# Four reorderings of projection work, and score products on GpSimd summed by ScalarE, in a transformer layer on eight cores

## The edit

1. The first NI = 4 blocks of the first strip are projected together, weight piece by weight piece (`proj_first`); their x pieces are all fed first.
2. The last two strips are run block by block, both strips in turn (`strip_of`, `block_of`); statistics, norm, transposes and stores of a block follow its own last slot, and the sums of the last two blocks go to tiles of their own.
3. Units below 96 use six PSUM banks instead of four, and where a slot has at most two pieces to split, VectorE makes them after its first background item.
4. The gamma tiles have 2 buffers instead of 4, ScalarE takes them ahead of its score sums, and the loads of constants and stores of attention output stand later in SyncE's order.
5. The products of every fourth run of scores are made by GpSimd into SBUF, and ScalarE sums them there. The plan counts them as free for VectorE.

```diff
+def strip_of(u):
+    return u // 8 if u < NM else NSTRIP - 2 + (u - NM) % 2      # NM = NU - 16
+def block_of(u):
+    return u % 8 if u < NM else (u - NM) // 2
+def last_slot(tb):
+    return NSLOT - 16 + 2 * tb + 1
     for q in range(4):
-        per.setdefault(-1, []).append(("X", 0, 0, q))
+        for tb in range(NI):
+            per.setdefault(-1, []).append(("X", 0, tb, q))
...
-BG = ([("sc", st, i, (0.62 if by_act(i) else C_SC) * RUNS[i][4] + 0.3) ...
+BG = ([("sc", st, i, 0.0 if by_act(i) else C_SC * RUNS[i][4] + 0.3) ...
...
-GB = 4
+GB = 2
+AB = 4
...
-        return u % 6 if u >= NL0 else u % 4
+        return u % 6 if u >= NL0 or u < 96 else u % 4
...
+        def proj_first():
+            for j in range(16):
+                need_piece(W_IDX[(0, j)])
+                for tb in range(NI):
+                    need_piece(X_IDX[(0, tb, j // 4)])
+                    e.matmul(bank_of(tb), xs_ap(tb, 0, j), w_ap(j, 0), start=(j == 0), stop=False)
+                    e.matmul(bank_of(tb), xs_ap(tb, 0, j), w_ap(j, 1), start=False, stop=False)
+                    m = e.matmul(bank_of(tb), xs_ap(tb, 1, j), w_ap(j, 0), start=False, stop=(j == 15))
...
-            i = v - (NSLOT - 8) - 5
-            if i in (0, 2, 4, 6):
-                tr_x2(i // 2, SUM)
-            i = v - (NSLOT - 8) - 3
-            if i in (0, 2, 4, 6):
-                tr_x2(i // 2, RAW)
+            for i in range(4):
+                if v == last_slot(2 * i + 1) + (4 if i < 3 else 3):
+                    tr_x2(i, SUM)
+            for i in range(4):
+                if v == last_slot(2 * i + 1) + 2:
+                    tr_x2(i, RAW)
...
     # VectorE, a slot
-            if u is not None:
-                for k in FEEDS[u]:
+            late = [] if u is None else FEEDS[u]
+            if len(late) > 2 or late and PLAN[v]["bg"][0] == PLAN[v]["bg"][1]:
+                for k in late:
                     low(k)
+                late = []
...
                 for b in range(*PLAN[v]["bg"]):
+                    if b == PLAN[v]["bg"][0] + 1 or b + 1 == PLAN[v]["bg"][1]:
+                        for k in late:
+                            low(k)
+                        late = []
-                    if kind == "sc":
+                    if kind == "sc" and (st, i) not in RD:
                         score(st, i)
...
     # ScalarE, a slot
+            for g in GAM.get(v, []):
+                ...
             for b in (range(*PLAN[v]["bg"]) if v < NSLOT else ()):
                 ...
                 elif kind == "sc" and (st, i) in RD:
                     run_sum(st, i)
-            for g in GAM.get(v, []):
-                ...
...
     # GpSimd
+        def products(st, i):
+            gi, b0, si, t0, n = RUNS[i]
+            r = st * NG + gi
+            e.wait_ge(dv_q, 8 * st + 8)
+            e.wait_ge(kv_ld[r % KVN], KV_CNT[r])
+            if RD[(st, i)] >= 1:
+                e.wait_ge(ac_rd, RD[(st, i)])
+            e.tensor_tensor(ap(gam, 1024, [[1, 512 * n]]), ap(ab[st % 2], t0 * 512, [[1, 512 * n]]),
+                            ap(kv, (r % KVN) * KVB * 512 + b0 * 512, [[1, 512 * n]]), ALU.mult).then_inc(po_pr, 1)
...
+                while todo and todo[0][0] * NR + todo[0][1] < runs_before(r):
+                    products(*todo.pop(0))
                 if r >= KVN:
                     b = r - KVN
                     if b < 4 * NG:
-                        e.wait_ge(dv_s, (b // NG) * NR + GR[b % NG + 1])
+                        n = (b // NG) * NR + GR[b % NG + 1]
+                        e.wait_ge(dv_s, runs_dve(n))
+                        if runs_pool(n):
+                            e.wait_ge(po_pr, runs_pool(n))
```

More of the change, by code:

```diff
@@ L126 @@
 US_MM = 0.216
+NI = 4
+NM = NU - 16
+def strip_of(u):
+    return u // 8 if u < NM else NSTRIP - 2 + (u - NM) % 2
+def block_of(u):
+    return u % 8 if u < NM else (u - NM) // 2
 def unit(u):
-    return STRIPS[u // 8] + (u % 8,)
+    return STRIPS[strip_of(u)] + (block_of(u),)
+def last_slot(tb):
+    return NSLOT - 16 + 2 * tb + 1
 S_OF = {(s[0], s[1], s[3]): i for i, s in enumerate(STRIPS)}
@@ L150 @@
 for _u in range(NU):
-    _S = _u // 8
-    if _u % 8 == 7 and LASTW[_S]:
+    _S = strip_of(_u)
+    if block_of(_u) == 7 and LASTW[_S]:
         PU[_u] = ("w", CB[_S] + len(STRIPS[_S][2]))
@@ L162, in feed_table @@
     for q in range(4):
-        per.setdefault(-1, []).append(("X", 0, 0, q))
+        for tb in range(NI):
+            per.setdefault(-1, []).append(("X", 0, tb, q))
         for i in range(4):
             per[-1].append(("W", 0, 4 * q + i))
-    for tb in range(1, 8):
+    for tb in range(NI, 8):
         for q in range(4):
@@ L178, in feed_table @@
                 at = fu - 7 + i if i < 6 else fu - 1
+            elif S < NSTRIP - 1:
+                at = fu - 8 + i
             else:
-                at = fu - 8 + i
+                at = fu - 16 + min(i + 1, 7)
             per.setdefault(at, []).append(("W", S, i))
@@ L246, with runs_dve, runs_pool @@
     RD_END.append(len(RD))
-BG = ([("sc", st, i, (0.62 if by_act(i) else C_SC) * RUNS[i][4] + 0.3) for st in range(4) for i in range(NR)]
+def runs_dve(n):
+    return n - sum(1 for _i in range(n) if by_act(_i % NR))
+def runs_pool(n):
+    return n - runs_dve(n)
+BG = ([("sc", st, i, 0.0 if by_act(i) else C_SC * RUNS[i][4] + 0.3) for st in range(4) for i in range(NR)]
       + [("rmix", 0, 0, 6.0)]
@@ L484, in build_nc @@
     p1c = pad
+    xsum = {nm: sb("xsum" + nm, 1024, at=at) for nm, at in
+            (("S1", o_w), ("S3", o_w + 4096), ("S2", o_w + 8192), ("S4", o_stg + 4096))}
     u2 = sb("u2", 512, at=o_acc + 61440)
@@ L517, in build_nc @@
     dv_s = sem("dv_s")
+    po_pr = sem("po_pr")
     ac_rd = sem("ac_rd")
@@ L524, in build_nc @@
     ao_st = [sem("ao_st%d" % i) for i in range(2)]
-    ao_ld = [sem("ao_ld%d" % i) for i in range(GB)]
+    ao_ld = [sem("ao_ld%d" % i) for i in range(AB)]
     ac_g = sem("ac_g")
@@ L627, in part_ap @@
     def part_ap(nm, i, off, n):
+        if i == 3 and nm[0] == "S":
+            return ap(xsum[nm], off, [[1, n]])
         b, c0 = PLACE[nm]
@@ L719, in proj @@
             kind, st, js, half, tb = unit(u)
-            S = u // 8
+            S = strip_of(u)
             if bank_before(u) is not None:
@@ L733, in proj @@
             for i, j in enumerate(js):
+                if u < NI:
+                    break
                 if tb == 0 and NEWW[S]:
@@ L753, in tr_ao @@
             elif n == 0:
-                e.wait_ge(dv_s, 4 * NR)
+                e.wait_ge(dv_s, runs_dve(4 * NR))
             if st < 2:
                 k = AO_N[(st, tb)]
-                src, off = gam, (k % GB) * 512
-                e.wait_ge(ao_ld[k % GB], 16 * (k // GB + 1))
+                src, off = gam, (k % AB) * 512
+                e.wait_ge(ao_ld[k % AB], 16 * (k // AB + 1))
             else:
@@ L829, in _ @@
         e.wait_ge(c_ld, 48)
-        for v in range(NSLOT + 4):
+        for v in range(NSLOT + 3):
             u = PLAN[v]["u"] if v < NSLOT else None
-            if u is not None:
+            if u == 0:
+                proj_first()
+            elif u is not None:
                 proj(u)
@@ L841, in _ @@
                     tr_ao(st, tb)
-            if v == NSLOT + 2:
-                first(0, 0)
-                first(0, 1)
-            i = v - (NSLOT - 8) - 5
-            if i in (0, 2, 4, 6):
-                tr_x2(i // 2, SUM)
-            i = v - (NSLOT - 8) - 3
-            if i in (0, 2, 4, 6):
-                tr_x2(i // 2, RAW)
+            for i in range(4):
[4 more added lines that the diff above has]
+                    tr_x2(i, RAW)
         for p in range(NPR):
-            for q in range(2 if p == 0 else 0, 7):
+            for q in range(7):
                 first(p, q)
@@ L946, in score @@
                 e.wait_ge(dv_q, 8 * st + 8)
-            if i == GR[gi]:
+            if GR[gi] == i or i == GR[gi] + 1 and (st, i - 1) in RD:
                 kv_wait(st, gi)
             e.drain(fusable=True)
[L950 to L955, removed]
             e.tensor_tensor(pair[:, 0:512 * n], ap(ab[st % 2], t0 * 512, [[1, 512 * n]]),
@@ L1086, in sums @@
                 e.wait_ge(ac_p, p + 1)
+                if p == 0:
+                    e.wait_ge(rh_st[3], 32)
             e.drain(fusable=True)
@@ L1125, in _ @@
             low(k)
-        for v in range(NSLOT + 5):
+        for v in range(NSLOT + 4):
             pu = PLAN[v - 1]["u"] if 1 <= v <= NSLOT else None
@@ L1132, in _ @@
                 threshold(0)
-            tb = v - (NSLOT - 8) - 2
-            if 0 <= tb < 8:
-                norm(tb, ap(acc, acc_row(tb), [[1, 2048]]), lnmv, lnrs, ac_ln, dv_x2)
+            for tb in range(8):
+                if v == last_slot(tb) + 2:
+                    norm(tb, ap(acc, acc_row(tb), [[1, 2048]]), lnmv, lnrs, ac_ln, dv_x2)
             if 1 <= v <= NSLOT:
@@ L1138, in _ @@
                     tr_low(TR_N[(st, tb)], tb, 4 * st)
```

(90 more changed lines are left out.)

25 lines of the change are left out of this document (10 added, 15 removed).

## The computation

```python
q = _rmsnorm(x @ wq.T + bq, gq).reshape(B, L, H, D)
k = _rmsnorm(x @ wk.T + bk, gk).reshape(B, L, H, D)
v = (x @ wv.T + bv).reshape(B, L, H, D)
idx = (np.arange(L)[None, :] - shifts[:, None]) % L        # 16 shifts, 0 to +-1024
k_sh, v_sh = k[:, idx], v[:, idx]
q_all = jnp.stack([q] + [jnp.roll(q, c, axis=-1) for c in (1, 2, 4, 8)], axis=0)
scores = jnp.einsum('cblhd,bslhd->blhsc', q_all, k_sh) * scale
attn = jax.nn.softmax(jnp.einsum('blhsc,c->blhs', scores, w_mix[0]), axis=-1)
out = jnp.einsum('blhs,bslhd->blhd', attn, v_sh).reshape(B, L, H * D) @ wo.T + bo
x = _layernorm(x + out)
# quantize(w) = clip(round(w / (mean|w| + eps)), -1, 1)
hidden = sigmoid(x @ quantize(w1).T) * (x @ quantize(w2).T)
return _layernorm(x + hidden @ quantize(w3).T)
```

## Where the time went without the edit

| | us |
|---|---|
| median of 3 runs | 3989.49 |
| lowest, highest | 3989.32, 4334.9 |
| profiled execution, its time | 3996.51 |
| its span on the slowest core (core 3) | 3994.9 |
| busy in the span: TensorE | 3773.3 (94%) |
| VectorE | 2807.9 (70%) |
| ScalarE | 1100.8 (28%) |
| GpSimd | 713.4 (18%) |
| mean granted TensorE clock, cores | 0.969 to 0.976 |

### Profiler output for the unedited kernel

How to read it: one execution, slowest core, us unless ns; L and a number is a source line. 1 busy time by engine, 2 the same in 40 slices (tenths; PEclk the granted TensorE clock), 3 DMA queues, 4 the chain that set the end, 5 groups by cost and what they waited for, 6 DMA issues and landing times.

```text
span 3994.9 us, 56350 instructions; the slowest of 8 cores (3960.8 to 3994.9 us)
## 1 busy us (share of the span) xinstructions
PE 3773.3 (94%) x17318; PEld 1717.1 (43%) x17318; DVE 2807.9 (70%) x4482; ACT 1100.8 (28%) x3150; POOL 713.4 (18%) x612
## 2 busy tenths in 40 slices
PE   7999899989798999799998699999999999999998
PEld 2444344434343444344444444444444444444443
DVE  5527788868788897686857555555688887667765
ACT  3432433333323114344520233333333320000000
POOL 0002101121111211221100433333333331000000
PEclk9999899999899999899999699999999999999999
DMA  7859656787676867876762267777878886847743
GB/s 214 247 178 296 194 152 187 247 257 237 194 237 206 293 203 259 269 261 219 237 208 77 108 221 240 228 241 218 253 257 258 262 263 202 296 153 234 225 152 133
DMA packets 335177, 880.56 MB, mean 220 GB/s; under 512 B 38432, under 2 KB 38688, under 8 KB 322336
## 3 DMA queue, kind: packets, MB, share of 16 engines
q1 hardware_dynamic: 239952, 608.48, 48.9%
q0 software_dynamic: 54784, 197.16, 15.9%
q10 hardware_dynamic: 40144, 71.33, 4.8%
HBM read 744.70 MB, written 132.13 MB: 219 GB/s over the span
## 4 chain that ended last, share of the span: by engine, by line
PE 59%; DVE 17%; DMA 12%; DVEq 6%; issue 3%; ACT 3%; SPq 1%; ACTq 0%; POOL 0%; POOLq 0%
PE bank L802 8%; PE bank L803 8%; PE pair L802 6%; PE pair L803 6%; PE bank L741 5%; PE bank L742 5%; PE bank L743 5%; DVE ab L987 5%; DVE pair L956 4%; DVEq L949 4%; PE bank L822 4%; PE bank L823 4%; PE pair L822 4%; PE pair L823 4%; DMA kv<-v_h 3%
## 5 line engine op out<-in xcount | busy, mean ns | idle before, releaser
L741 PE MATMUL bank<-ws,xs 128*128 128x512 bf16 x2992 | 1146.2, 383 | 133.8 <-DVE ws L922 120.7
L742 PE MATMUL bank<-ws,xs 128*128 128x512 bf16 x2992 | 1146.0, 383 | 0.0
L743 PE MATMUL bank<-ws,xs 128*128 128x512 bf16 x2992 | 1145.1, 383 | 0.0
L741 PEld LDWEIGHTS bank<-ws,xs 128*128 128x128 bf16 x2992 | 294.8, 99 | 514.6 <-issue 175.6
L743 PEld LDWEIGHTS bank<-ws,xs 128*128 128x128 bf16 x2992 | 295.1, 99 | 361.1 <-issue 14.4
L742 PEld LDWEIGHTS bank<-ws,xs 128*128 128x128 bf16 x2992 | 294.6, 98 | 349.9 <-issue 10.3
L1077 DVE TENSOR_SCALAR qa<-fw,th 128x1024 bf16<-128x1024 f32 x352 | 265.1, 753 | 208.2 <-PE bank L823 79.4
L987 DVE SCALAR_TENSOR_TENSOR ab<-kv,sc,ab 128x128 f32<-128x128 f32 x1440 | 391.3, 346 | 21.4 <-DMA kv<-v_h 20.9
L1404 POOL DMA_DIRECT2D kv<-k_h x208 | 143.4, 690 | 1142.8 <-DVE sc L959 679.7
L956 DVE TENSOR_TENSOR pair<-ab,kv 128x1024 f32<-128x1024 f32 (+1 forms) x224 | 242.1, 1081 | 72.5 <-DMA kv<-k_h 52.3
L822 PE MATMUL pair<-q,hid 128*128 128x512 bf16 x704 | 266.8, 379 | 4.0 <-DMA hid<-hd_h 1.9
(11 more groups left out here) (131 smaller groups left out, 5191.2 us busy)
## 6 DMA issues: line engine op xcount, KB each, us to landing
fw<-w SPq DMA_DIRECT2D x352, 512.0 KB, 7.1
gam<-w SPq DMA_DIRECT2D x176, 512.0 KB, 7.0
kv<-k_h POOLq DMA_DIRECT2D x168, 512.0 KB, 7.6
kv<-v_h POOLq DMA_DIRECT2D x168, 512.0 KB, 7.0
xs<-xs_h SPq DMA_DIRECT2D x56, 1024.0 KB, 11.5
gam<-w SPq DMA_DIRECT2D x176, 256.0 KB, 5.3
sg_h<-sg ACTq DMA_DIRECT2D x88, 256.0 KB, 6.7
sg<-sg_h SPq DMA_DIRECT2D x88, 256.0 KB, 6.7
```

What stands on the lines that cost most here:

```text
L741: e.matmul(bk, xs_ap(tb, 0, j), w_ap(ci, 0), start=(i == 0), stop=False)
L742: e.matmul(bk, xs_ap(tb, 0, j), w_ap(ci, 1), start=False, stop=False)
L743: m = e.matmul(bk, xs_ap(tb, 1, j), w_ap(ci, 0), start=False, stop=(i == n - 1))
```

## On the chip

The edit cost 0.71% of the run time.

The changed kernel took 4019.74 us (median of 4 runs, 4015.32 to 4020.69). Against the kernel before (3989.32 and 3989.49 us) the recorded ratio is 1.0071, with a 95% interval of 1.0051 to 1.0091: slower, by 0.7%. The forecast was 3930 us, in a range of 3880 to 3980. Runs in which the cores of one die had a lower clock are left out of every ratio and every list of runs from here on.

What follows compares the result with a forecast made beforehand. TensorE was taken to bound the kernel up to about 2240 us. Gains of 35 (weight waits), 3 (opening) and 22 us (turn to the feed-forward part) sum to 60 us, giving 3930 us, range 3880 to 3980.

Steps and rivals of the forecast that it cites:

- the opening: First strip, four blocks interleaved: done near 58 us, block 4 starting near 78; loss 37 instead of 40 us, gain about 3.
- the turn to the feed-forward part: Last two strips interleaved: the stretch after the last projection near 29 us instead of 47; 22 us gained with the clock.
- The wait for weights: TensorE's waits for split pieces at weight switches, 97.9 us: a third, 30 us, goes, 35 with the clock.
- the clock: TensorE's lowered clock: some 5 us gained behind the weight waits; also counted in the 22 us at the feed-forward turn.
- The strongest way to lose: GpSimd, blocked in products, issues key loads late, VectorE starves and queries wait: 4030 us; chance of slower 0.04.

## Review

### Why the prediction was wrong

**The main cause.** The change counts every fourth run of scores as free in the plan that hands VectorE its background work, since GpSimd now makes the product. VectorE did not become that much freer, so the plan gave it more scores per slot than it could do; it came late to the weight pieces at the switches of weights, and TensorE stood there: from 150 to 1100 us it waited 75.2 us for these pieces, where it had waited 59.1 before and waits 43.3 with the old cost in the plan (means of the eight cores). With this one number set back, and the products still on GpSimd, the kernel went from 0.7% slower than the kernel before (ratio 1.0071) to 0.4% faster (0.9957, interval 0.9937 to 0.9977). With it set back for the last of four score strips only it stayed slower (1.0055), and it gained nothing with softmax, and the gamma sum behind it, held back to slot 113 and after (1.0075), nor with the gamma sum alone three slots later (4027.7 and 4032.2 us, beside 3995 to 4002 us of the kernel before).

**What bounds the kernel: right, and too narrow.** I had TensorE as the bound up to 2240 us, with three places of loss: the switches of weights, the opening and the turn to the feed-forward part. All three were places where the time changed. But TensorE waits there for VectorE, and I priced TensorE's waits without asking what the plan would now ask of VectorE.

**The wait for weights: the step that failed.** I wrote that the plan would fill the freed VectorE time with other work, and that a third of the 97.9 us of waits, with the clock 35 us, would still go. It fills more than was freed. The plan took 101 us of cost out; VectorE's scores, waits included, shrank by 23 us (679.4 to 656.4), because its other products went from 1081 to 1370 ns while GpSimd worked beside it, and it waited 92 instead of 73 us ahead of them (slowest cores; 20.6 us less as the mean of all). I had the 2.35 us of a GpSimd product in the sum, as time on GpSimd, and nothing for what it does to VectorE. By 1100 us TensorE was 108 products behind the kernel before, 23 us, where I had a gain; 24 of them it had lost in the opening. With the cost set back it was 48 ahead, 10 us. The third itself was near: over 60 to 2150 us, as the mean of the cores, the waits for weight pieces were 88.4 us before and 62.7 with the cost set back, 26 us less where I had 30; in the changed kernel they were 76.7, with 26.6 us of a new wait for the gamma sum beside them. But it did not come from where I had it: from 150 to 1100 us the waits were 59.1 us before, 43.3 with the cost set back and GpSimd's products, and 44.0 with the products on VectorE and the old opening besides. So another part of the change relieves the switches. That it is SyncE, released earlier by the reordered gamma tiles, was not measured on its own.

**The opening: mechanism right, sign wrong.** I expected the four blocks done near 58 us and block 4 started near 78, after three query evacuations, for a gain of 3 us. They were done by 60 us, with 194 products in the windows; the next product began at 82.9 us, after 22.9 us of waiting. The evacuations took 6.2 us each, near the 6 I had, but the first of them began only at 62.5, and two weight pieces came between. By 150 us the opening was 22 products, 5 us, behind on the slowest cores. Opening the first strip block by block again, with the old cost and the products on VectorE, moved the time by 0.07%, inside the interval, and by 300 us had made 1191 products where the kernel before had made 1207: the interleaving is a part of this loss only.

**The turn to the feed-forward part: right direction, mis-sized.** I took 22 us. From the last evacuation of the output projection to the first sum of the feed-forward part it went from 72.3 to 51.1 us (mean of the cores), 21 us, where I had 18 before the clock. But the interleaved strips ahead of it took longer, and the feed-forward part took 4 us more: from the first unit of the output projection's second half to the end the gain is 10 us. I had priced the last stretch and given the transposes placed between the projections no cost; whether it is they that lengthened the strips no run shows.

**The strongest way to lose.** As the way to a slower kernel I named GpSimd blocked in products, key loads late, VectorE starved, 4030 us. The time is near, the way is not. VectorE's wait for key loads rose by only 21 us (52.3 to 73.1); at a stop of TensorE from 470 to 490 us it was 94 to 96% busy, not starved. Moving the products off GpSimd, with the old cost in the plan, made the kernel no faster (0.9977 instead of 0.9957). That the time came near 4030 us is luck.

**What stays open.** Six banks, the pieces that are split after a background item, and the 2 gamma buffers were not run apart, nor was any cost between nothing and the old one, nor the packed plan without GpSimd's products. ScalarE waited 63.1 us for gamma tiles with 2 buffers (60 to 2150 us); with 4 it was 17.1. With the cost set back the kernel is 0.4% faster than before, and the traces place some 8 us of its mean gain of 19.5 us at the turn; the rest is not divided.

### What to carry to other kernels

When work moves to another engine, write into the planner what the first engine is seen to gain, contention included, not the cost of what was moved: here 101 us were booked and 23 us came. In an order that is fixed beforehand a late item sits in front of the feed of the engine that bounds the kernel. Here a cost of nothing, far too low, gave 1.0071, and the old cost, too high since VectorE's scores were 30 us shorter than before (mean of the cores, waits included), 0.9957. And when TensorE's longest wait looks like the cause, move it alone: here a wait of 28 us fell to 3 and the time did not improve.

### What the runs showed of the hardware

A product with both inputs in SBUF is held up on VectorE by a GpSimd operation that reads SBUF, in the worst pairs for its whole length and somewhat more. One of 1024 columns takes 1.23 us alone; with a GpSimd product beside it one took 3.85 us, 2.62 more, while GpSimd's own kept 2.35 (VectorE's timeline of the kernel after, then GpSimd's):

```profile
379.71 3.85 DVE L1001 TENSOR_TENSOR pair<-ab,kv 128x1024 f32<-128x1024 f32 x1 [0.93 <-DMA kv<-k_h]
383.63 1.23 DVE L1004 TENSOR_REDUCE sc<-pair 128x8 f32<-128x1024 f32 x1
```

```profile
380.10 2.35 POOL L1456 TENSOR_TENSOR gam<-ab,kv 128x1024 f32<-128x1024 f32 x1
```

53 of VectorE's 224 products on this core took over 1.3 times the shortest of their form, none before. Sums from PSUM kept their mean of 1074 ns in every kernel.

Which of the two pays goes by which starts first. On the eight cores 476 pairs of a VectorE product of 1024 columns and a GpSimd product overlap. GpSimd's record begins first in 302 of them, and in 285 of these VectorE's product is over 0.2 us longer than alone. VectorE's begins first in 174: where it leads by over 0.5 us, in 138, it is never that much longer; where it leads by less, in 36, it is in 26. And GpSimd pays in its turn: its products of 1024 columns took 2356 ns on average when no VectorE product of scores was running at their start, and 2575 ns when one was (224 each).

The Trainium skill, SBUF — State Buffer, "Who interferes with whom", states that a VectorE instruction with two SBUF inputs contends with a GpSimd instruction that reads SBUF, that one with at most one SBUF input outside the two-port modes doesn't, and that the shared ports are an exclusive lock. The rows agree on all three: 1370 against 1081 ns, 1074 unchanged for sums that read PSUM alone, 2.62 us added by an operation of 2.35. The same section has the order of issue decide who blocks. The 476 pairs agree with it but for leads of under 0.5 us. The pair above is one of these, VectorE's record begins 0.39 us before GpSimd's and yet VectorE waited; that a record's start lies somewhat ahead of the first access would explain it, and is not shown.
